# Regrouping the output products of a state attention: eight value products, then the state products, one start mark per bank

## What was changed

`outputs` issued, tile by tile, the value products of both heads and then the state products of both heads, each tile's columns opened with a start mark of their own and closed with a stop mark. It now issues the value products of all four tiles, eight products, and behind them the state products of all four. Only the first product into each bank carries the start mark; the last state product of each bank carries the stop mark. The checker of accumulation groups is told to skip these products.

```diff
                     t = 4 * h + b
                     for a_ in range(2):
                         out = bank(keys[a_])[:, b * P:(b + 1) * P]
-                        mm = pe.matmul(out, atw[:, t, a_, :], v[:, t, a_, :], start=True, stop=t == 0)
+                        mm = pe.matmul(out, atw[:, t, a_, :], v[:, t, a_, :], start=b == 0, stop=False,
+                                       skip_group_check=True)
+                for b in range(4):
+                    t = 4 * h + b
                     for a_ in range(2 if t else 0):
                         r = slice(64 * a_, 64 * a_ + 64)
                         mm = pe.matmul(bank(keys[a_])[:, b * P:(b + 1) * P], pb[r, t * P:(t + 1) * P], s2[r, t, :],
-                                       start=False, stop=True, tile_position=(64 * a_, 0))
+                                       start=False, stop=b == 3, tile_position=(64 * a_, 0), skip_group_check=True)
                         if b == 3:
                             mm.then_inc(full[bank_of[keys[a_]]], 1)
```

## What the kernel has to compute

```python
def _L2_attn_ref(hs, ...):
    ...
    es = jnp.exp(s)                      # slot scores, 64 per head
    enz = jnp.exp(-z)
    A = jnp.where(mask, einsum('bhtd,bhjd->bhtj', q, k) * scale, 0.0)
    ok = enz * einsum('bhtj,bhjm->bhtm', A, es)
    qv = softmax(ok, axis=-1)
    W2 = jnp.where(mask, einsum('bhtm,bhjm->bhtj', qv * enz, es), 0.0)
    o = einsum('bhtj,bhjd->bhtd', W2, v)
    ...                                  # norm, gate, output projection
```

## The kernel as it stood

| | kernel before |
|---|---|
| median of 3 runs, us | 2784.68 |
| lowest and highest, us | 2775.67, 2786.64 |
| profiled execution, us | 2789.25 |
| its span, us | 2787.5 |
| mean granted TensorE clock | 0.928 |
| TensorE matmul busy, us | 2531.3 (91%) |
| VectorE busy, us | 1627.8 (58%) |
| ScalarE busy, us | 1259.5 (45%) |
| GpSimd busy, us | 1289.6 (46%) |

### Profiler output for the unedited kernel

The page is one execution under the profiler, slowest core; times in us unless marked ns, Lnnn a source line. Parts: engine busy times, 40 slices in busy tenths (PEclk is TensorE's granted clock), DMA queues, the critical chain, the costliest instruction groups (busy, mean ns, idle before and its releaser), DMA issues. The chain is left out here.

```text
span 2787.5 us, 40697 instructions
## 1 busy us (share of the span) xinstructions
PE 2531.3 (91%) x14471; PEld 1686.6 (61%) x14474; DVE 1627.8 (58%) x2168; ACT 1259.5 (45%) x2174; POOL 1289.6 (46%) x1130
## 2 busy tenths in 40 slices
PE   6887999878999999999878888789999989998798
PEld 4444777654444444444664446578888867776676
DVE  4663555577666766664436633477767745554555
ACT  4464333464555555555334552256555543333222
POOL 4100344486888888888521003254545523442243
PEclk9798999898999999999976979899999998998799
DMA  1000111121101101010000001100100001110111
GB/s 58 1 2 15 35 46 48 44 79 38 39 16 38 39 24 38 16 35 1 27 24 1 1 1 49 52 22 20 31 20 20 21 10 41 45 45 15 30 42 41
DMA packets 39709, 81.63 MB, mean 29 GB/s; under 512 B 7552, under 2 KB 21120, under 8 KB 39040
## 3 DMA queue, kind: packets, MB, share of 16 engines
q1 hardware_dynamic: 39264, 79.41, 10.2%
q10 hardware_dynamic: 288, 0.13, 0.0%
HBM read 59.07 MB, written 2.62 MB: 22 GB/s over the span
## 5 line engine op out<-in xcount | busy, mean ns | idle before, releaser
L2017 DVE TENSOR_REDUCE a1h_mseg<-bank 128x2 f32<-128x1024 f32 x256 | 302.7, 1222 | 187.3 <-PE bank L1774 173.4
L63 POOL TENSOR_TENSOR f_wh<-f_raw,ones_r 128x768 fp32r<-128x768 f32 (+1 forms) x74 | 111.8, 1511 | 545.6 <-PE bank L464 367.2
L1951 ACT ACTIVATE a1h_prob<-bank 128x512 f32<-128x512 f32 x366 | 206.1, 598 | 165.8 <-PE bank L1834 83.8
L1754 POOL TENSOR_TENSOR a_qk<-a_qk,a1h_prob 128x512 f32<-128x512 f32 x186 | 238.7, 1315 | 50.8 <-ACT a1h_prob L1951 50.8
L453 PE MATMUL bank<-x_norm_h,f_wh 128*128 128x512 f32 x592 | 244.2, 412 | 6.5 <-PEq L3247 2.5
L453 PE MATMUL bank<-x_norm_l,f_wh 128*128 128x512 f32 x592 | 238.7, 403 | 0.0
L453 PE MATMUL bank<-x_norm_h,f_wl 128*128 128x512 f32 x592 | 237.5, 401 | 0.0
L656 DVE SCALAR_TENSOR_TENSOR f_tf<-bank,f_bias,f_sg 128x512 f32<-128x512 f32 x148 | 111.0, 751 | 191.8 <-PE bank L453 185.4
L1832 PE MATMUL bank<-a1h_ql,a1h_k 128*128 128x512 f32 x512 | 203.2, 397 | 0.0
L544 ACT ACTIVATE f_hhi<-f_hf 128x512 fp32r<-128x512 f32 x124 | 78.3, 632 | 276.3 <-DVE f_hf L664 276.3
L1847 PE MATMUL bank<-a1h_prob,a_v 128*64 128x512 f32 x732 | 179.8, 604 | 0.0
(11 more groups left out here) (595 smaller groups left out, 6337.8 us busy)
## 6 DMA issues: line engine op xcount, KB each, us to landing
f_raw<-in_l_w_dram SPq DMA_DIRECT2D x66, 385.0 KB, 3.1
a1h_st_q<-a_qk SPq DMA_DIRECT2D x128, 128.0 KB, 2.4
l2a_qkraw<-in_l2a_wqk_dram SPq DMA_DIRECT2D x32, 128.0 KB, 2.1
l2a_vraw<-in_l2a_wvg_dram SPq DMA_DIRECT2D x8, 512.0 KB, 3.8
f_raw<-in_l_w_dram SPq DMA_DIRECT2D x8, 449.0 KB, 3.3
a_qk<-l_keys SPq DMA_DIRECT2D x24, 128.0 KB, 2.8
a1p_raw<-in_l1a_w_dram SPq DMA_DIRECT2D x20, 128.0 KB, 2.1
a_qk<-in_l1a_wo_dram SPq DMA_DIRECT2D x16, 128.0 KB, 2.1
```

The lines of the kernel that those rows point to most:

```text
L63: return pool.tensor_tensor(dst, src, one.to_broadcast(list(src.shape)), ALU.mult)
L1754: pool.tensor_tensor(out, first, slot_of[t % NP], ALU.add).then_inc(sum_done, 1)
L1951: act.activation(slot_of[t % NP], core.bank[2 + t % 3][:, :], ACT.Exp, scale=scale).then_inc(p_ready, 1)
L2017: dve.tensor_reduce(mseg[:, :, qb, s], spare(("A", n, k))[:, :, :], AX.X, ALU.max).then_inc(a_read, 1)
```

## On the chip

Run time stayed within half a per cent, down by 0.39%.

| | before | after |
|---|---|---|
| median of 7 executions, us | 2784.68 | 2771.22 |
| lowest and highest, us | 2775.67, 2786.64 | 2766.14, 2777.4 |
| ratio, 95% interval | | 0.9961 [0.9943, 0.9978] |
| profiled execution, us | 2789.25 | 2769.77 |
| its span, us | 2787.5 | 2768.1 |

A forecast was written before the change was run, and what follows sets the result against it. TensorE was taken as the bound in the third layer's state attention; 1.17 and 0.73 us made 1.90 us per pair, 15.2 us over eight pairs, taken as 15 us: 2769.5 us forecast, range 2759 to 2779.

The forecast's parts named there:

- TensorE as the bound in this stage: Third layer's state attention: matmuls fill 61.53 of a pair's 62 us, so what output products cost on TensorE is on the path.
- the alternation pays for its switches: Output products of a half: value passes cost 0.16 us alternating against 0.124 us unmixed, state passes 0.105 against 0.068 us.
- a second half: Output products in the second half of a head pair: 4.24 us becomes 3.07 us, 1.17 us less.
- a first half: Output products in the first half of a head pair: 3.53 us becomes 2.80 us, 0.73 us less.
- The rival, a lower granted clock through denser work: Stage's clock falls from 1.00 to 0.928: 33 us more, less 15, about 2802 us; slower by over 0.5% had 0.04.
- TensorE's wait for GpSimd's masks in the last pair: Last pair, no projections between, TensorE already waited 1.1 us on a mask: some tenths of its gain may become wait.

## Review

### Why the prediction was right, and which step missed

**The main cause.** The kernel became faster because TensorE no longer goes back and forth between 128-row value products and 64-row state products. Going there and back costs 0.39 us; five such returns per pair of heads fell away, in eight pairs. The stretch of the eight pairs' output products shrank from 412.2 to 396.4 us, 15.8 us, at a granted clock of 1.00 in both kernels. Four runs carry this. With the new start and stop marks but the old order the stretch stayed at 412.2 us. With the alternation kept and each state product moved two tiles away from the value product of its columns, it stayed at 412.1 us, so it is not the adding into freshly written columns. With two tiles' values and two tiles' states by turns, three of five returns gone, a middle pair's outputs took 1.18 us less, against 1.96 us for all five: 0.39 us each both times. With the state products widened to 128 rows, so that no shape changes (and the output is no longer the right one), the stretch took 403.5 us in the old order, though a state pass then takes 0.11 us instead of the 0.056 us of an unmixed 64-row pass. In the last two kernels a lower clock in the last pair added 0.6 and about 0.3 us to the stretch; their middle pairs ran at full clock.

**Where the 0.39 us sit.** Four state passes between value products take 0.42 us. Sixteen in a row take 1.09 us and eight 0.64 us, so four passes as such are worth 0.22 us, and 0.20 us are the change of shape. Four value passes between state products take 0.64 us and 0.45 us where all products have one shape: 0.19 us again. Half of the price so shows in each group's time. The single starts divide it by direction: on the way there the first state pass starts 0.20 us behind the last value pass (2043.78 against 2043.57) instead of 0.11 us, and the next state passes 0.21 us behind the first ones instead of 0.11 us; on the way back both gaps are the same again (2044.00, 2044.20, 2044.41). So each change costs about 0.2 us, half before the new shape starts and half behind its first passes. The weight loads show the form of it. Inside an unmixed run a weight load starts 0.11 us ahead of its own matmul, while the matmul before it still streams; at the change, load and matmul start together. Weight loads (PEld) and matmuls around one change, each row from its own window:

```profile
2043.46 0.19 PEld L2547 LDWEIGHTS bank<-l2a_v,l2a_atw 128*128 128x128 f32 x1
...
2043.57 0.28 PE L2547 MATMUL bank<-l2a_v,l2a_atw 128*128 128x128 f32 x1
...
2043.78 0.19 PEld L2550 LDWEIGHTS bank<-l2a_s_,l2a_pb_ 64*128 64x128 f32 x2
2043.78 0.38 PE L2550 MATMUL bank<-l2a_s_,l2a_pb_ 64*128 64x128 f32 x2
...
2044.20 0.38 PE L2547 MATMUL bank<-l2a_v,l2a_atw 128*128 128x128 f32 x1
2044.20 0.19 PEld L2547 LDWEIGHTS bank<-l2a_v,l2a_atw 128*128 128x128 f32 x1
```

The Trainium skill, "TensorEngine Tiling (Array Packing)", section "Key Properties", says: "Changing tiling mode (not just tile) drains the TensorE". The runs agree: changing the shape there and back costs 0.39 us, and changing only between the upper and lower rows, which the state products do from head to head, leaves them at 0.056 us a pass. What the traces show of it is the gaps between the starts.

**The prediction, point by point.** It took TensorE as the bound in this stage, with every saved microsecond on the path. Up to the last state product this held: the whole gain of the middle pairs stands in the stretch. It said that the alternation pays for its switches, priced that by comparing passes in the mixed order with passes in a run, and got 1.17 us for a second half and 0.73 us for a first half, 15.2 us for eight pairs. A middle pair gave 4.15 - 2.97 = 1.18 us and 3.53 - 2.75 = 0.78 us, the whole stretch 15.8 us. That the second half fits to 0.01 us is partly luck, since both of its terms were too long: 4.24 us for the old order, measured 4.15 us, and 3.07 us for the new one, measured 2.97 us. The run of eight value passes from which it took 0.124 us a pass has the way out to a state product in it; without it a pass takes 0.111 us, and doubling the eight counted that way out twice. The first half was sized 0.05 us short: its sixteen value passes take 1.88 us, not 1.98 us, and its twelve state passes 0.87 us, not 0.82 us. The rival, a lower granted clock through denser work, did not come: the stretch stayed at 1.00.

**The step that missed** is the loss at the end of the stage. The prediction expected some tenths of a microsecond to turn into TensorE's wait for GpSimd's masks in the last pair. That wait stayed as it was, 1.08 us. Instead the wait for GpSimd's scaled outputs, ahead of the last transposes, grew from 0.82 to 2.00 us. In the last pair the two halves stand back to back. The chain from the first half's squares over the sums and the root to GpSimd's scaling starts earlier only by the first half's own gain: the transposes begin 8.78 us after the first value pass before and 7.99 us after, 0.79 us sooner. TensorE's part became 1.97 us shorter (7.96 us from first value pass to the end of the state passes, then 5.99 us), so 1.18 us of it are a longer wait. The same wait was 1.60 us with three of the five returns gone, and 0.82 us with the marks alone. Behind that wait the granted clock of the closing stretch was 0.80 instead of 0.89, more of the output projections ran at the lower of the two levels, 1.2 GHz (starts 0.43 us apart instead of 0.23 us), and from the transposes to the last product it took 14.48 us instead of 14.02 us. No run shows whether the longer wait is what kept the clock at the lower level for longer. Together that gives back 1.6 to 1.7 us, where 0.2 us had been allowed, and 14.1 us remain. The forecast gain of 15 us came near this because two misses offset each other in part: the stretch gave 0.6 us more than the sum, the end of the stage took 1.5 us more than allowed.

**The time.** 2769.5 us was forecast and 2771.22 us measured. The medians are 13.5 us apart, and the ratio 0.9961 [0.9943, 0.9978] stands for 6 to 16 us; the 14.1 us of the trace lie in it. Why the untouched rest of the program differs by some microseconds from execution to execution stays open; over the timed executions of the kernel after, the mean granted clock goes from 0.932 at 2766.14 us to 0.927 at 2777.4 us. For a gain that stands right at half a per cent, such a spread decides on which side of the mark it falls.

### What to carry to other kernels

On a TensorE-bound stage, count the changes between products of different tile shape in TensorE's program order: at the full clock two of them, there and back, took 0.39 us here, as much as seven of the 64-row passes between them, and grouping by shape takes it away where the sums still fit in PSUM and one opening mark per bank can serve the whole group. A smaller product is not cheaper for its size alone: in groups of four passes, a tile's 128-row and 64-row products took 1.06 us, and 0.89 us with the 64-row ones padded to 128 rows. In groups of eight passes it came out nearly equal, 1.73 us for two tiles against 1.78 us padded. When TensorE's work in the last round of a pipeline is shortened, look at what comes behind it, because there nothing is left to fill the wait.

### What the runs showed of the hardware that was not expected

That the version with the state products padded to 128 rows would come out as cheap as the one with three of the five returns gone was not expected: 403.5 and 403.4 us. In a middle pair they take 6.53 and 6.50 us. Value passes of 128 columns took 0.111 us each in a stream of 128-row products of that size, and 64-row passes 0.056 us when both row halves are in use, half of it: in a run of them two passes start 0.007 us apart and the next two 0.11 us behind. The Trainium skill, "TensorEngine Tiling (Array Packing)", section "Theoretical Speedup", gives up to 2x for a dimension of at most 64; the trace agrees with 0.111 / 0.056, as long as the products stay unmixed.

The stage also has an alternation that costs nothing. The slot sums (lines 2487 and 2490) alternate two kinds of product, and in the code each of the second kind directly follows the product whose columns it adds into; but both use 64-column tiles of all 128 rows. TensorE's timeline of the kernel before, with the value states behind (line 2508), which are of the same tile shape and one kind only:

```profile
2017.12 0.44 PE L2487 MATMUL bank<-l2a_atw,l2a_estm 128*64 128x128 f32 x4
2017.33 0.44 PE L2490 MATMUL bank<-l2a_qt,l2a_s_ 128*64 128x128 f32 x4
2017.55 0.44 PE L2487 MATMUL bank<-l2a_atw,l2a_estm 128*64 128x128 f32 x4
...
2024.13 1.75 PE L2508 MATMUL bank<-l2a_v,l2a_estm 128*64 128x128 f32 x28
2025.81 0.50 PE L716 MATMUL bank<-l2a_ogh,l2a_woh 128*128 128x512 f32 x1
```

The mixed ones go at 0.22 us for four passes, 0.054 us each; the unmixed 28 take 1.68 us to the next start, 0.060 us each with the change of shape behind them. So mixing two kinds of product costs nothing here where the tile shape is kept, even where each adds into columns just written. The trace of the kernel before thus already spoke against a cost of adding into freshly written columns.
